# Router, counting and the last 384 tokens of two mixture-of-experts stages in a fused two-layer kernel

**Profile.** How to read it: one execution, slowest core, us unless ns; L and a number is a source line. 1 busy time by engine, 2 the same in 40 slices (tenths; PEclk the granted TensorE clock), 3 DMA queues, 4 the chain that set the end, 5 groups by cost and what they waited for, 6 DMA issues and landing times.

```text
span 779.7 us, 13864 instructions
## 1 busy us (share of the span) xinstructions
PE 669.3 (86%) x4528; PEld 523.5 (67%) x4528; DVE 509.7 (65%) x1160; ACT 323.9 (42%) x604; POOL 277.3 (36%) x268
## 2 busy tenths in 40 slices
PE   5889995967899997499999999999999988999970
PEld 4569994967888887475444444444488987888860
DVE  7976767466555859837666666665967575556663
ACT  1234453211344443113676667666523212444430
POOL 0125652053704237153102543220280367006075
PEclk9999997567799999799999999999998799999995
DMA  8899100013556655055545456500400143457565
GB/s 316 296 341 339 53 0 1 0 69 108 174 178 204 202 163 152 26 152 103 93 76 108 97 97 121 79 21 17 196 11 1 44 147 128 130 164 236 159 202 188
DMA packets 60695, 101.24 MB, mean 130 GB/s; under 512 B 10732, under 2 KB 51212, under 8 KB 59864
## 3 DMA queue, kind: packets, MB, share of 16 engines
q1 hardware_dynamic: 48920, 78.86, 34.4%
q0 software_dynamic: 6912, 18.88, 7.6%
q10 hardware_dynamic: 4800, 2.66, 2.0%
HBM read 65.75 MB, written 49.80 MB: 148 GB/s over the span
## 4 chain that ended last, share of the span: by engine, by line
PE 65%; DVE 21%; issue 6%; DMA 3%; ACT 2%; POOL 1%; SPq 0%; POOLq 0%; DVEq 0%; ACTq 0%
PE PS L1588 10%; PE PS L1590 8%; PE PS L1589 8%; PE PS L1941 8%; PE PS L1916 5%; PE PS L1925 5%; PE PS L1837 3%; PE PS L1949 3%; PE PS L2032 2%; PE PS L1722 2%; DVE stats L1077 2%; PE PS L1758 2%; PE PS L1737 2%; DVE MX L1501 2%; PE PS L1735 1%
## 5 line engine op out<-in xcount | busy, mean ns | idle before, releaser
L1501 DVE TENSOR_REDUCE MX<-PS 128x2 f32<-128x576 f32 x144 | 108.6, 756 | 61.1 <-PE PS L1925 60.1
L885 ACT ACTIVATE PR<-PS 96x768 f32<-96x768 f32 x144 | 115.9, 807 | 56.1 <-PE PS L1916 55.5
L611 POOL DMA_INDIRECT gb<-results,posI x72 | 73.6, 1023 | 135.0 <-DMA results<-yb 114.5
L602 POOL DMA_INDIRECT slots<-xaug,posI x72 | 71.6, 994 | 98.6 <-DVEq L1265 77.9
L1941 PE MATMUL PS<-PR,VA 128*32 128x288 f32 x768 | 66.9, 423 | 0.6 <-ACT yr L919 0.6
L1925 PE MATMUL PS<-KS,QS 48*128 48x288 f32 x288 | 54.3, 373 | 7.6 <-DVE MX L1501 6.0
L1916 PE MATMUL PS<-QS,KS 50*96 50x384 f32 x288 | 59.7, 412 | 1.0 <-DMA QS<-scrM 0.6
L1398 DVE TENSOR_TENSOR xsl<-PS,xsh 128x512 fp32r<-128x512 f32 x58 | 40.0, 691 | 29.0 <-ACT xsh L788 28.6
L628 POOL TENSOR_TENSOR ql<-qf,qh 128x288 fp32r<-128x288 f32 x24 | 19.1, 800 | 108.5 <-ACT qh L856 108.3
L1916 PEld LDWEIGHTS PS<-QS,KS 50*96 50x96 f32 x288 | 23.2, 157 | 49.0 <-ACT PR L885 24.8
L794 ACT ACTIVATE sgr<-PS 128x256 f32<-128x256 f32 x58 | 22.4, 386 | 80.8 <-PE PS L1590 80.8
(11 more groups left out here) (310 smaller groups left out, 1869.2 us busy)
## 6 DMA issues: line engine op xcount, KB each, us to landing
xg<-slots SPq DMA_DIRECT2D x58, 256.0 KB, 3.5
results<-yb SPq DMA_DIRECT2D x58, 256.0 KB, 2.3
slots<-in_pads SPq DMA_DIRECT2D x2, 3712.0 KB, 25.2
results<-in_pads SPq DMA_DIRECT2D x2, 3712.0 KB, 35.4
QS<-scrH SPq DMA_DIRECT2D x28, 144.0 KB, 4.5
W1raw<-in_w SPq DMA_DIRECT2D x2, 1920.0 KB, 9.6
W0raw<-in_w SPq DMA_DIRECT2D x1, 3456.0 KB, 12.2
scrH<-qh SPq DMA_DIRECT2D x8, 432.0 KB, 2.5
```

The lines of the kernel that those rows point to most:

```text
L602: pool.indirect_dma_start(slots[:, :], row_at(ap=posI[:, c, j:j + 1], axis=0), xaug[:, j, :], None, bounds_check=NTILE * P - 1, oob_is_err ...
L611: pool.indirect_dma_start(gb[L][:, j % NGB, c, :], None, results[:, :], row_at(ap=posI[:, c, j:j + 1], axis=0), bounds_check=NTILE * P - 1 ...
L885: A_(PR[0:KT, ca:cb + 1:cb - ca, :], PS[0:KT, b:b + 2, 0:CW], ACT.Exp).then_inc(s["e_exp"], 1)
L1501: V.tensor_reduce(MX[:, hf, z:z + NSH // 2 + 1:NSH // 2], PS[:, b:b + 2, 0:POS], AX_X, ALU.max).then_inc(s["e_mx"], 1)
```

**Timings so far.**

| | before |
|---|---|
| median of three runs | 786.66 us |
| profiled execution's own time | 781.46 us |
| its span | 779.7 us |
| TensorE (PE) matmul busy | 669.3 us, 86% |
| VectorE (DVE) busy | 509.7 us, 65% |
| ScalarE (ACT) busy | 323.9 us, 42% |
| GpSimd (POOL) busy | 277.3 us, 36% |
| layer 0: preparation | 130 to 152 us |
| layer 0: shared expert and choice | 152 to 197 us |
| layer 0: pairs | 197 to 299 us |
| layer 0: combines and norm for the attention | 299 to 330 us |
| layer 1: preparation | 584 to 606 us |
| layer 1: shared expert and choice | 606 to 653 us |
| layer 1: pairs | 653 to 752 us |
| layer 1: last gathers, combines, output | 752 to 779.7 us |

**Task.**

```python
# layer 0: x is the layer-normed h, [2304, 256]; I = 128, 8 experts, top 2
scores = sigmoid(x @ router_weight.T)
# two groups of four experts; the better group by its two best (scores + bias) is kept
masked = where(score_mask > 0, scores + correction_bias, 0.0)
topk_idx = top_k(masked, 2)[1]
topk_w = take_along_axis(scores, topk_idx, axis=1)
topk_w = topk_w / (topk_w.sum(-1) + 1e-20)
y = einsum('tei,eih->teh', silu(x @ w_gate) * (x @ w_up), w_down)
routed = einsum('teh,te->th', y, comb)        # comb: topk_w at the two experts, else 0
h = h + routed + silu(x @ sw_gate) * (x @ sw_up) @ sw_down
...
# layer 1: the weight of an expert is the mean of its tokens' shares
scores = sigmoid(x @ gate_w.T + lb_bias)
topw, topi = top_k(scores, 2); topw = topw / (topw.sum(-1) + 1e-8)
for e in range(8):
    m = topi == e
    wmean = (topw * m).sum() / max(m.sum(), 1)
    out = out + where(m.any(-1), mlp(x, e) * wmean, 0)
h = h + out + mlp(x, shared)                  # the shared expert is 256 wide here
```

**Patch.** Logits: the router's weights become the stationary operand and a group's 384 tokens the moving one, six matmuls into an 8-row result, which ScalarE copies out and TensorE transposes back (before: twelve matmuls of 16 or 8 columns). Counts: VectorE adds the choices of the tiles in a phase up by shifted additions, and two matmuls per phase give the rest. Phases: two, of 6 and 9 token tiles (19 and 25 slot tiles, 22 pairs). The last group of three token tiles isn't placed, scattered or gathered: all 8 experts run over its 384 tokens behind the pairs, and VectorE adds each result to h with a weight that is zero where the token didn't choose the expert. Filler matmuls stand ahead of and in layer 0's preparation and ahead of its pairs. The moments at which tiles are combined are set anew.

```diff
...
 HALVES = (1, 2)
-UB = (0, NG * HALVES[0])
-GB = (0, NG)
-
-PHG = (2, 3, 1)
+UB = (0, NG + NE)
+GB = (0, NG + NE)
+
+PHG = (2, 3)
 NPH = len(PHG)
 J0 = [GT * sum(PHG[:n]) for n in range(NPH)]
 NJ = [GT * n for n in PHG]
 PTL = [2 * n + NE - 1 for n in NJ]
 T0 = [sum(PTL[:n]) for n in range(NPH)]
-PARTS = ((0,), (1, 2))
+DG = sum(PHG)
+NSP = DG * GT
+SX = (1, NJ[0] + 2)
+SXD = SX[1] + NJ[1]
+RPAD = 8
 CUT = NJ[0]
-NPAIR = (sum(PTL) + 1) // 2
+NPAIR = sum(PTL) // 2
 NTILE = 2 * NPAIR
...
+        def logits(L, g):
+
+            act.wait_ge(s["f_lg"], L * NG + g + 1)
+            A_(lgT[:, g % 2], PS[0:NE, 6, 0:GW], ACT.Copy).then_inc(s["f_lgT"], 1)
+
...
+
+            U, G = UB[L] + HALVES[L] * NG, GB[L] + NG
+
+            def unit(n):
+
+                act.wait_ge(s["u_gu"], U + n + 1)
+                A_(sgd[:, n % 2], PS[:, n % 2, 0:GW], ACT.Silu).then_inc(s["u_silu"], 1)
+                act.wait_ge(s["u_mul"], U + n + 1)
+                wait(act, s["u_dn"], G + n - 1)
+                A_(ahd[:, n % 2], aad[:, n % 2], ACT.Copy).then_inc(s["u_ah"], 1)
...
-                ins.then_inc(s["f_sel"], 1)
+            own(V.tensor_scalar(sel[:, SX[part]:SX[part] + n, :], t1[:, z, :], 1.5, None, ALU.is_lt))
+            own.settle()
+            a, nj = SX[part], NJ[part]
+            own(V.tensor_tensor(run0[:, RPAD:RPAD + nj, :], sel[:, a:a + nj, :], sel[:, a - 1:a + nj - 1, :], ALU.add))
+            src, dst = run0, run1
+            for k in (2, 4, 8):
+                if k < nj:
+                    own.settle()
+                    own(V.tensor_tensor(dst[:, RPAD:RPAD + nj, :], src[:, RPAD:RPAD + nj, :], src[:, RPAD - k:RPAD - k + nj, :], ALU.add))
+                    src, dst = dst, src
+            own.settle()
+            dve.sem_inc(s["f_sel"], 1)
...
+        def counted(ph):
+
+            return run1 if NJ[ph] <= 4 or NJ[ph] > 8 else run0
+
...
+            own(V.scalar_tensor_tensor(out=rbase[:, :], in0=first[:, ph, :], scalar=float(P), in1=R[:, 0:NE], op0=ALU.mult, op1=ALU.add))
+            own.settle()
+            own(V.tensor_tensor(q1[:, z, :], counted(ph)[:, RPAD:RPAD + nj, :], rbase[:, :].unsqueeze(1).broadcast_to([P, nj, NE]), ALU.add))
+            own.settle()
+            own(V.tensor_tensor(q1[:, z, :], q1[:, z, :], sel[:, SX[ph]:SX[ph] + nj, :], ALU.mult))
             own.settle()
...
+
+            def gated_all(n):
+
+                dve.wait_ge(s["u_silu"], U + n + 1)
+                wait(dve, s["u_ah"], U + n - 1)
+                V.tensor_tensor(aad[:, n % 2], sgd[:, n % 2], PS[:, 2 + n % 2, 0:GW], ALU.mult).then_inc(s["u_mul"], 1)
+
+            def low_all(n):
+
+                dve.wait_ge(s["u_ah"], U + n + 1)
+                V.tensor_tensor(ald[:, n % 2], aad[:, n % 2], ahd[:, n % 2].bitcast(F32), ALU.subtract).then_inc(s["u_al"], 1)
+
+            def accumulate_all(n):
+
+                b = 4 + 2 * (n % 2)
+                dve.wait_ge(s["u_dn"], G + n + 1)
+                dve.wait_ge(s["u_acc"], G + n)
+                for t in range(GT):
+                    hj = h[:, DG * GT + t, :]
+                    ins = V.scalar_tensor_tensor(out=hj, in0=PS[:, b + t // 2, (t % 2) * D:(t % 2) * D + D], scalar=dw[:, t, n:n + 1], in1=hj, op0=ALU.mult, op1=ALU.add)
+                ins.then_inc(s["u_acc"], 1)
+
+            def combine_at(i):
+
+                for j in range(NSP):
+                    if COMBINE[j] == i:
+                        combine_stats(j) if L == 0 else combine(1, j)
             row_low(0)
...
+                if i >= NPAIR:
+                    n = i - NPAIR
+                    gated_all(n)
+                    low_all(n)
+                combine_at(i)
+            for n in range(2, NE + LAG):
+                if n < NE:
+                    gated_all(n)
+                accumulate_all(n - LAG)
+                if n < NE:
+                    low_all(n)
+                combine_at(NPAIR + n)
         invert(0, REST)
...
-            own.settle()
-            moments(g * GT, GT)
+        for g in range(2, NG):
+            if g >= PHG[0]:
+                for j in range(g * GT, g * GT + GT):
+                    if g == DG:
+                        if j == DG * GT:
+                            dve.wait_ge(s["u_acc"], NG + NE)
+                        own(bn(j, h[:, j, :]))
+                    elif COMBINE[j] >= NPAIR + NE + LAG:
+                        combine_stats(j)
+                own.settle()
+                moments(g * GT, GT)
...
             ins.then_inc(s["n_T"], 1)
-        def logits(L, g):
-
-            c, part = FFN[L], int(g >= PHG[0])
+        def router(L, c, g, bank):
+
             pe.wait_ge(s["n_lo"], STAGE[c] + g + 1)
             pe.wait_ge(s["n_hi"], STAGE[c] + g + 1)
+            wait(pe, s["f_lgT"], L * NG + g)
+            split3(PS[0:NE, bank, 0:GW], [(rwh[L][:, k], rwl[L][:, k], xTh[:, k, ds(g * GW, GW)], xTl[:, k, ds(g * GW, GW)]) for k in range(KC)])\
+                .then_inc(s["f_lg"], 1)
+
+        def router_back(L, g, b, bank):
+
+            pe.wait_ge(s["f_lgT"], L * NG + g + 1)
+            if g == PHG[0]:
+                pe.wait_ge(s[("f_sig", "f_raw")[L]], 1)
             for t in range(GT):
-                j = g * GT + t
-                z, a = slice(j * P, j * P + P), (j - part * CUT) * 2 * NE
-                all_, high = PS[:, 7 - part, a:a + 2 * NE], PS[:, 7 - part, a:a + NE]
-                for k in range(KC):
-                    M(all_, xTh[:, k, z], rwx[L][:, k, :], start=(k == 0), stop=False)
-                for k in range(KC):
-                    ins = M(high, xTl[:, k, z], rwx[L][:, k, 0:NE], start=False, stop=(k == KC - 1))
-            ins.then_inc(s["f_lg"], 1)
-
-        def prep(L, bank):
-
-            c = FFN[L]
-            for g in range(NG + 1):
-                if g < NG:
-                    if g > 1:
-                        pe.wait_ge(s["n_lo"], STAGE[c] + g - 1)
-                    transpose_group(c, g, xaug[:, g * GT:g * GT + GT, :], bank(g))
+                c = (g * GT + t) * NE
+                ins = nc.tensor.transpose(PS[:, bank, c:c + NE], lgT[:, b, t * P:t * P + P], ident[0:NE, 0:NE])
+            ins.then_inc(s["f_lgt"], 1)
+
+        def fill(n, bank):
+
+            for _ in range(n):
+                M(PS[:, bank, 0:GW], W_h[0][:, 0:P], W_h[0][:, P:P + GW], start=True, stop=True)
+
+        def prep(c, L):
+
+            for g in range(NG):
+                if g > 1:
+                    pe.wait_ge(s["n_lo"], STAGE[c] + g - 1)
+                transpose_group(c, g, xaug[:, g * GT:g * GT + GT, :], g % 2 * 2 + 2)
+                if g == 1:
+                    fill(8, 7)
                 if g:
-                    logits(L, g - 1)
-
-        def rank(part, R):
-
-            for ph in PARTS[part]:
-                a, n = J0[ph] + ph, NJ[ph]
-                r = R[ph]
-                M(r, lt[:, :], sel[:, a:a + n + 1, :], start=True, stop=False)
-                for j in range(n):
-                    M(r[:, j + 1:n + 1, :], ones[:, :], sel[:, a + j:a + j + 1, :].broadcast_to([P, n - j, NE]), start=False, stop=(j == n - 1))
+                    router(L, c, g - 1, 6)
+                if g > 1:
+                    router_back(L, g - 2, g % 2, 7)
+            router(L, c, NG - 1, 6)
+            router_back(L, NG - 2, 0, 7)
+
+        def rank(ph, r):
+
+            rows = (run1 if NJ[ph] <= 4 or NJ[ph] > 8 else run0)[:, RPAD + NJ[ph] - 1, :]
+            M(r[:, 0:NE], lt[:, :], rows, start=True, stop=True)
+            return M(r[:, NE:2 * NE], ones[:, :], rows, start=True, stop=True)
...
                 xs = [(xTh[:, c, g * GW:g * GW + GW], xTl[:, c, g * GW:g * GW + GW]) for c in range(KC)]
                 split3(PS[:, b, 0:GW], [(Gh[:, e, c], Gl[:, e, c], *xs[c]) for c in range(KC)])
                 if n == 0:
+                    router_back(L, NG - 1, 1, 7)
                     pe.wait_ge(s["f_sel"], NPH * L + 1)
-                    pe.wait_ge(s["f_raw"], 2 * L + 1)
-                    rank(0, {0: PS[:, 7, 2 * P:2 * P + (NJ[0] + 1) * NE].rearrange("p (j e) -> p j e", e=NE)})
+                    rank(0, PS[:, 6, GW:GW + 2 * NE]).then_inc(s["f_rank"], 1)
                 if n == RANK_N[L]:
-                    pe.wait_ge(s["f_sel"], NPH * L + NPH)
-                    R = PS[:, 2 + b, GW:GW + (NT - CUT + len(PARTS[1])) * NE].rearrange("p (j e) -> p j e", e=NE)
-                    rank(1, {ph: R[:, J0[ph] - CUT + ph - 1:J0[ph] - CUT + ph + NJ[ph], :] for ph in PARTS[1]})
+                    pe.wait_ge(s["f_sel"], NPH * L + 2)
+                    rank(1, PS[:, 2 + b, GW:GW + 2 * NE]).then_inc(s["f_rank"], 1)
                 if L == 1 and n == SUM_N:
...
+            Dh, Dl = w_part(W_h[L], L, 2), w_part(W_l[L], L, 2)
+
+            def gate_up_all(n):
+                wait(pe, s["u_mul"], U + n - 1)
+                xs = [(xTh[:, c, DG * GW:TOK], xTl[:, c, DG * GW:TOK]) for c in range(KC)]
+                for u in range(2):
```

(150 more changed lines are left out.)

41 lines of the change are left out of this document (22 added, 19 removed).

**Predicted.** TensorE was taken to bound the pairs, GpSimd's gathers the end, VectorE layer 0's tail and TensorE at 0.57 clock its preparation. Gains of 7 + 0 + 5 + 3 + 2.5 + 1 = 18.5 us gave 768 us, range 758 to 780.

**Effect.** The edit saved 4.5% of the run time.

The changed kernel takes 750.8 us, the median of four runs (747.5 to 752.12), against 785.68 us for the kernel before: a ratio of 0.9553, 95% interval 0.9512 to 0.9594. That is 34.9 us less, where 18.5 us and a range of 758 to 780 us were forecast. The profiled execution's span is 749.9 us, 29.8 us less than the one of before; the other 5 us come from the choice of executions, as the profiled one of before is faster than its median (781.46 us) and the changed kernel's slower (752.12 us).

A forecast was written before the change was run, and what follows sets the result against it.

The forecast's parts named there:

- the terms behind the pairs: Ends of both layers: 7 us gained from layer 1's last gathers, 0 from layer 0's tail.
- the terms ahead of the pairs: Preparation and shared stage: 5 and 3 us gained in layer 0, 1 and 2.5 us in layer 1.
- layer 1's front, given 3.5 us: Layer 1 before its pairs: 2 to 3 us from counts and one phase less, 1 us from the preparation.
- Layer 0's front, given 8 us: Layer 0 before its pairs: 5 us from its preparation, 3 us from its shared stage.
- The half clock of the preparation, 0.57: Layer 0's preparation, held by TensorE: wide router matmuls and fillers raise the clock and give 5 us.
- The filler matmuls were given a gain in the sum: Layer 0's preparation: fillers raise the clock, part of a 5 us gain that is net of their cost.
- The exchange of seven pairs for eight dense units: Each layer's routed stages, on TensorE: about 23 us dropped, 25 or 27 us added; even or a 2 to 4 us loss.
- the stretch from layer 0's first pair to layer 1's preparation: Layer 0's tail on VectorE: three combines less save 3 us, which the longer dense block gives back; taken as 0.
- the rival of 5 us units: Dense units held by VectorE's combines at 5 us instead of 3.2; both layers lose some 14 us, 796 us; slower: chance 0.06.
- The end of layer 1: The third phase's last six gathers, 7.9 us together, go; the end moves forward 6 to 8 us, taken as 7.

The follow-up runs named there:

- old counts alone: The changed kernel without its fillers, with the counts by small fp32 matmuls put back and the wide router matmuls kept: 753.54 us, ratio 0.9574.
- old logits alone: The changed kernel without its fillers, with the narrow logits matmuls put back and the new counts kept: 755.85 us, ratio 0.9594.

**Why the prediction was wrong in size.**

The forecast was faster, 786.7 to 768 us; measured were 34.9 us less, 750.8 us, outside the range of 758 to 780. The direction and the terms behind the pairs held; the terms ahead of the pairs were too small. Below, a layer's front is the stretch from the first transpose of its preparation to the first transposed slot rows: preparation, shared expert, choice. In the traces the kernel is 29.8 us shorter where 18.5 were forecast, and the two fronts hold 9.7 of those 11.3 us.

- **The main cause of the outcome: the stages ahead of the pairs.** They are 23.9 of the 29.8 us (13.6 in layer 0, 10.3 in layer 1). Wide logits matmuls and counts by additions together are worth 28.8 us by ratio: the kernel with only the dense block and the two phases took 776.6 us, and with both of the others added, without fillers, 746.4 us. 22.3 us of it lie in the two fronts of the traces; some 5 lie between the fronts, where the code is the same and the clock differed. Before, TensorE ran 24 us in layer 0 and 17 us in layer 1 at a granted clock of 0.50 and 0.51, with narrow matmuls (16 and 8 columns of logits, then small counts) back to back; in the changed kernel both preparations have 1.00. With the narrow logits back in the changed kernel the clock fell again, to 0.53 and 0.51, the time was 760.3 us, 5.8 us more by ratio, and the fronts were 10.5 us longer; with 72 filler matmuls ahead of these logits the clock was 0.86 and 0.91, the time 754.7 us, and the fronts 2.9 us shorter again, although that kernel does more. The Trainium skill, TensorE: Matmul & The Clock Gate, section What's actually happening, says that the engine's clock is halved or full by how busy the engine has been recently. Here the profile calls TensorE busy for 8.00 of the 8 us in which the clock fell in layer 1 and for all 17 us behind the fall, so the busy time that the profile prints doesn't foretell the clock in this kernel.
- **Failed step: layer 1's front, given 3.5 us, measured 10.3.** The forecast took 1 us for the preparation and 2 to 3 for the counts and one phase less. The clock was 1.00 when the preparation began and 0.51 from 597 to 614 us; 17 us at half clock is up to 8.5 us of loss, and no term stood for it. In the changed kernel it fell for 3 us only. The forecast named a low clock in layer 0 alone, while in layer 1 before the mean was 0.80 over the preparation (584 to 606 us) and 0.91 over the 47 us behind it.
- **Layer 0's front, given 8 us, measured 10.9** with the later start counted in (13.6 less 2.7). The half clock of the preparation, 0.57, was priced at 5 us; it went on to 158 us, through the shared expert's first group and the counts, and the mean from 152 to 197 us was 0.69.
- **The filler matmuls were given a gain in the sum and cost 5 us.** Without them the kernel took 746.4 us, against some 752 for the changed kernel by ratio on that chip. The clock has 1.00 from 138 to 158 us without them, and the 24 ahead of layer 0's pairs stand in front of rows that have arrived and delay them from 182.9 to 187.2 us.
- **The exchange of seven pairs for eight dense units was right.** A unit, one expert over the last 384 tokens, was priced at 3.16 us and repeats after 3.15 us; the stretch from layer 0's first pair to layer 1's preparation was given 0 and moved by 0.5 us. VectorE idles 0.88 us per unit, so the rival of 5 us units, 796 us, fell.
- **The end of layer 1 was right:** 7 us forecast, as the third phase's six gathers go; 8.1 measured from the first pair to the end. The last gather goes out at 741.5 us, 8.4 us before the end; before it went out at 772.1, 7.6 us before it. Dense block and phases by themselves took 776.6 us, 11 us less than before, of which 7 were forecast; the interval of 0.9785 to 0.9918 holds 6 to 17 us.

Open is how the 28.8 us divide between the clock and TensorE's own work. The counts' second part in layer 1 was 3.1 us of matmuls at the full clock (622.3 to 625.4 us) and takes 0.6 us now. In slices of 1 us, TensorE's busy time in the two fronts times the share of the clock that was missing is 34.6 us with old logits and counts and 9.8 us with both new, so the clock can be worth 25 us at most; this is an estimate from the two traces. No run held the clock while old logits and old counts both ran. Why the clock fell is open too: it also fell among matmuls of 384 columns, for 3 us at 607 us in the changed kernel and for 10 us at 147.6 us in the kernel with the old counts alone.

**What to carry to other kernels.**

Read the granted clock in slices of a few microseconds over every stretch that is bound by TensorE, and ask what work there costs at the clock it will have behind the change. A stream of matmuls of a few columns that costs little by its count can come with half the clock for everything behind it: the narrow logits did so in both layers in every kernel here that had them without fillers of their own. Turn such products so that the tokens are the moving columns. Test filler matmuls by taking them away once real matmuls are wide, above all those ahead of a wait that has already ended. Before a loss is put down to the changed stages, look where in the traces it lies: some of it can be in stages whose code is the same.

**What was not expected of the hardware.**

The clock fell to 0.50 while TensorE had no idle time by the profile (8.00 of 8 us busy from 590 to 598 us, 16.00 of 16 us from 598 to 614 us). It can fall in one execution and not in another where the code is the same: in the attention it was 0.62 from 350 to 368 us with fillers in layer 0 and 1.00 from 348 to 366 us without them. By ratio the old counts alone cost 6.9 us, the old logits alone 8.5, both 28.8, give or take some 6; in the fronts of the traces they cost 10.6, 9.8 and 22.3.
